# Convolution of a projected pair moved by one step, between z and the second dt matmul, with double-buffered shifted copies

**Profile.** How to read it: one execution, slowest core, us unless ns; L and a number is a source line. 1 busy time by engine, 2 the same in 40 slices (tenths; PEclk the granted TensorE clock), 3 DMA queues, 4 the chain that set the end, 5 groups by cost and what they waited for, 6 DMA issues and landing times.

```text
span 1865.4 us, 23175 instructions; the slowest of 8 cores (1846.9 to 1865.4 us)
## 1 busy us (share of the span) xinstructions
PE 1748.2 (94%) x8600; PEld 796.0 (43%) x8600; DVE 709.8 (38%) x1053; ACT 475.1 (25%) x595; POOL 211.5 (11%) x235
## 2 busy tenths in 40 slices
PE   4978988989889999999999889989999999999998
PEld 2433433434334444444444344444444444444444
DVE  4357476475683214123133353163332141231111
ACT  2356165263451102112012011241222021120110
POOL 3624244143130000000000100000000000000000
PEclk9999999999999999999999999999999999999999
DMA  8874456566536620021110832143452210211101
GB/s 257 173 137 104 114 119 125 144 133 138 179 79 204 219 91 29 31 77 46 46 68 24 177 127 81 32 173 125 152 184 83 90 35 31 72 46 46 46 1 57
DMA packets 56493, 190.85 MB, mean 102 GB/s; under 512 B 8223, under 2 KB 8479, under 8 KB 54080
## 3 DMA queue, kind: packets, MB, share of 16 engines
q1 hardware_dynamic: 42528, 129.19, 21.5%
q0 software_dynamic: 5792, 31.79, 10.8%
q10 hardware_dynamic: 8064, 28.38, 3.9%
HBM read 174.92 MB, written 52.43 MB: 122 GB/s over the span
## 4 chain that ended last, share of the span: by engine, by line
PE 78%; DVE 7%; DMA 5%; issue 4%; ACT 3%; DVEq 2%; SPq 1%; ACTq 0%
PE ps_s L582 35%; PE ps_s L684 16%; PE ps_s L557 5%; PE ps_s L453 4%; PE ps_s L799 3%; PE ps_s L728 3%; PE ps_s L717 3%; PE ps_s L757 3%; DMA shf<-xcr 2%; DMA ar<-xs 2%; DVE th L1039 2%; PE ps_s L493 1%; DVE bns L984 1%; PE ps_s L505 1%; DVE ub L1051 1%
## 5 line engine op out<-in xcount | busy, mean ns | idle before, releaser
L582 PE MATMUL ps_s<-xnt,wgu 128*128 128x512 bf16 x3072 | 672.7, 381 | 2.1 <-DVE ar L1244 2.1
L582 PEld LDWEIGHTS ps_s<-xnt,wgu 128*128 128x128 bf16 x3072 | 300.6, 98 | 365.7 <-issue 11.1
L684 PE MATMUL ps_s<-wd,hsb 128*128 128x512 bf16 x1536 | 334.4, 380 | 0.5 <-DVE xr L1146 0.5
L863 ACT ACTIVATE gs<-ps_s 128x512 f32<-128x512 f32 x192 | 114.6, 597 | 763.4 <-PE ps_s L582 763.1
L1074 DVE TENSOR_TENSOR hsb<-gs,ps_s 128x512 bf16<-128x512 f32 x192 | 131.9, 687 | 452.7 <-ACT gs L863 452.4
L453 PE MATMUL ps_s<-xnt,win 128*128 128x512 bf16 x1024 | 239.6, 388 | 2.7 <-DVE win L1018 1.4
L684 PEld LDWEIGHTS ps_s<-wd,hsb 128*128 128x128 bf16 x1536 | 150.5, 98 | 182.5 <-issue 2.5
L453 PEld LDWEIGHTS ps_s<-xnt,win 128*128 128x128 bf16 x1024 | 97.2, 100 | 129.9 <-issue 27.3
L1146 DVE SCALAR_TENSOR_TENSOR xr<-ps_s,xr 128x512 f32<-128x512 f32 x64 | 41.2, 686 | 253.0 <-PE ps_s L684 253.0
L557 PE MATMUL ps_s<-wout,yb 128*128 128x512 bf16 x512 | 114.1, 383 | 2.7 <-ACT xcr L825 2.7
L1051 DVE TENSOR_TENSOR_SCAN ub<-th,carry,ub 128x512 f32<-128x512 f32 x64 | 78.7, 1271 | 26.1 <-ACT th L855 24.1
(11 more groups left out here) (113 smaller groups left out, 1248.1 us busy)
## 6 DMA issues: line engine op xcount, KB each, us to landing
xr<-xs SPq DMA_DIRECT2D x56, 512.0 KB, 3.3
wgu<-wgu_c SPq DMA_DIRECT2D x48, 512.0 KB, 11.9
xt<-x SPq DMA_DIRECT2D x26, 512.0 KB, 7.1
shf<-xcr SPq DMA_DIRECT2D x96, 128.8 KB, 2.9
wgu_c<-wgu_i POOLq DMA_DIRECT2D x24, 512.0 KB, 6.3
wd<-wd_c SPq DMA_DIRECT2D x48, 256.0 KB, 6.9
win_stage<-w_in SPq DMA_DIRECT2D x8, 1024.0 KB, 14.6
xs<-xt SPq DMA_DIRECT2D x16, 512.0 KB, 3.6
```

What stands on the lines that cost most here:

```text
L582: i = e.matmul(psb[2 * (hi % 2) + gu], wgu[hi][:, col:col + P], fxnt[c % 2][:, dj * 512:(dj + 1) * 512], start=(dj == 0), stop=(dj == ND - 1))
L684: i = e.matmul(psb[4 + 2 * (tt % 2) + half], hsb[hi][:, tt * P:(tt + 1) * P], wd[hi][:, half * 512:(half + 1) * 512], start=(hi == 0), sto ...
L863: e.activation(gs[hi % 2][:], psb[2 * (hi % 2)], AF.Silu, scale=1.0 / 127.0).then_inc(f_silu, 1)
```

**Starting point.**

| | before |
|---|---|
| median of the runs | 1865.78 us |
| profiled execution: its time / span of its slowest core | 1866.98 / 1865.4 us |
| spans of the 8 cores | 1846.9 to 1865.4 us |
| busy share TensorE / VectorE / ScalarE / GpSimd | 94% / 38% / 25% / 11% |
| first layer | about the first 595 us of the span |
| ScalarE, mean of one (L843 tanh, 512 wide; a table load) | 600 ns; 1283 ns |

**Computes.**

```python
def mamba(x):                              # one sequence: 2048 x 1024, D_INNER = 2048
    xc, z = split(x @ W_in)
    u  = silu(causal_depthwise_conv4(xc, conv_w))
    dt_raw, B_raw = split(u @ W_x)         # 16 + 16 columns
    dt = clip(softplus(dt_raw @ W_dt + b_dt), 1e-4, 1)
    ub = u * (B_raw @ W_Bp)
    h[t] = h[t-1] * (1 - dt[t]) + ub[t]    # scan over time
    return ((h + D_param * u) * silu(z)) @ W_out
x = x + mamba(ln(x))
x = x + ffn(ln(x))                         # int weights / 127, hidden 3072
x = x + attention(ln(x))                   # causal, one head
x = x + ffn(ln(x))                         # the same weights
```

**Modification.** The copies shf get two buffers, the weights dg go down to one. On TensorE the convolution of chunk k+1 goes from the end of a step to between z and the second dt matmul, and one pair further behind its projection: conv(n+6) in step n, from p = 2, the last two behind the loop. On ScalarE the copy of xc goes from the end of a step to behind the first tanh. The output projection's second tile uses banks 4 and 5. At the start all four x tiles go in line on SyncE's queue with the weights behind them and no wait between; GpSimd's small loads come later, and ScalarE has an early Sqrt.

```diff
 # TensorE
                     z_pair(n)
+                if k + 1 < NKM and p >= 2:
+                    conv(n + 6)
                 dt_b(n, 1)
                 if k + 1 < NKM:
                     if n:
                         xc_pair(n + 8)
-                    if p >= 1:
-                        conv(n + 7)
...
+            if k + 1 < NKM:
+                conv(8 * k + 14)
             m_transpose(k + 2, 0)
             m_transpose(k + 2, 1)
             out_proj(k, 0, 0, 14)
...
-                    i = e.matmul(psb[2 * (tt % 2) + half],
+                    i = e.matmul(psb[OB[tt] + half],          # OB = (0, 4, 0, 2)
 # ScalarE
             th_out(n, 0)
-            if k + 1 < NKM and p >= 2:
-                u_out(n + 6)
+            if k + 1 < NKM and p >= 1:
+                xc_out(n + 7)
+            if k + 1 < NKM and p >= 3:
+                u_out(n + 5)
             z_out(n)
             th_out(n, 1)
             decay(n)
...
-            else:
+            elif p == 7:
                 xc_out(n + 8)
-                if p == 7:
-                    u_out(n + 7)
-                    u_out(n + 8)
+                for i in range(6, 9):
+                    u_out(n + i)
...
-        for tt in range(2):
-            e.dma_start(xt[tt][:], x_ext[tt * P:(tt + 1) * P, :]).then_inc(d_x[tt], 16)
...
+        e.activation(fsd[:, 4:8], eps[:], AF.Sqrt, bias=eps[:, 0:1])
 # SyncE
-        for tt in range(2, 4):
+        for tt in range(4):
             e.dma_start(xt[tt][:], x_ext[tt * P:(tt + 1) * P, :]).then_inc(d_x[tt], 16)
-        e.dma_start(dpar[:], d_par[:]).then_inc(d_const, 16)
-        for tt in range(2):
-            e.wait_ge(d_x[tt], 16)
...
         def shifts(n):
-            e.wait_ge(m_diag, n + 1)
+            e.wait_ge(m_halo, n + 1)
             e.wait_ge(m_xcev, n + 1)
-            e.wait_ge(m_cv, n)
+            e.wait_ge(m_cv, max(8, n - 1))
...
-                if p in (4, 7):
-                    for tt in range(2 * (p // 7), 2 * (p // 7) + 2):
+                if p in (5, 7):
+                    for tt in range(p - 5, p - 3):
 # GpSimd
             if n + 8 < NPAIR:
-                taps(n + 8)
+                head(n + 8)
...
+            if n + 8 < NPAIR:
+                if n % 8:
+                    taps(n + 7)
+                if n % 8 == 7:
+                    taps(n + 8)
             gated(n)
```

More of the change, by code:

```diff
@@ L28 @@
 NPAIR = NKM * 8
-CG = 2
-CW = P // CG
+CW = 64
+XB = 4 + TCM
+XC = 2 * XB
+RC = XC - 2
 TCF = 512
@@ L85, in build_nc @@
     mask = sb("mask_s", BASE + 256, 128, F32)
+    convg = sb("convg", BASE + 256, 64, F32)
+    whg = sb("whg", BASE + 512, 128, BF16)
     convw = sb("convw", BASE + 768, 64, F32)
@@ L120, in build_nc @@
     diag = [sb(f"diag{i}", F0 + 163840 + i * 4096, 2048, BF16) for i in range(2)]
[L122 to L130, removed]
+    shx = sb("shx", F0 + 163840, 4 * RC + XC, BF16)
+    shf = [shx[:, i * 2 * RC:(i + 1) * 2 * RC] for i in range(2)]
+    dg = sb("dg", F0 + 174144, 16 * CW, BF16)
+    xcr = [shx[:, 4 * RC:4 * RC + XC], sb("xcr1", F0 + 207424, XC, BF16)[:, :]]
+    fold = sb("fold_s", F0 + 209504, CW, BF16)
     sz = [sb(f"sz{i}", F0 + 176192 + i * 2048, 1024, BF16) for i in range(2)]
@@ L175, in build_nc @@
                                            S("d_wout"))
-    d_taps, d_shf = S("d_taps"), S("d_shf")
+    d_taps, d_shf = S("d_taps"), [S("d_shf0"), S("d_shf1")]
     d_win = [S(f"d_win{i}") for i in range(4)]
@@ L201, in build_nc @@
                                                S("m_y"), S("m_res"))
-    m_diag, m_g = S("m_diag"), S("m_g")
+    m_halo, m_diag, m_g = S("m_halo"), S("m_diag"), S("m_g")
     f_mv, f_sd, f_xn, f_tr, f_xnt = S("f_mv"), S("f_sd"), S("f_xn"), S("f_tr"), S("f_xnt")
@@ L215, in build_nc, with shifted @@
     a_ptr, a_ptev, a_av, a_x3 = S("a_ptr"), S("a_ptev"), S("a_av"), S("a_x3")
+    OB = (0, 4, 0, 2)
+    def shifted(n):
+        return 16 * 4 * (n // 2 - 3)
     ptg = [sum((q + 8) // 8 for q in range(qi)) for qi in range(NT + 1)]
@@ L318, in sp_program @@
             e.dma_start(win_stage[g % 4][:], w_in[g * P:(g + 1) * P, :]).then_inc(d_win[g % 4], 16)
-        e.dma_start(mask[:], mask_e[:]).then_inc(d_mask, 16)
         e.dma_start(convg[:], conv_wg[:]).then_inc(d_taps, 16)
@@ L323, in shifts @@
         def shifts(n):
-            e.wait_ge(m_diag, n + 1)
+            e.wait_ge(m_halo, n + 1)
             e.wait_ge(m_xcev, n + 1)
-            e.wait_ge(m_cv, n)
[L328 to L332, removed]
+            e.wait_ge(m_cv, max(8, n - 1))
+            for t in range(2):
+                for g in range(2):
+                    e.dma_start(shf[n % 2][t * CW:(t + 1) * CW, g * RC:(g + 1) * RC],
                                 xcr[n % 2][g * CW:(g + 1) * CW, 1 + t:1 + t + RC]
-                                ).then_inc(d_shf, 16)
+                                ).then_inc(d_shf[n % 2], 16)
         for k in range(NKM):
@@ L379, in sp_program @@
             load_down(0, hi)
+        e.dma_start(mask[:], mask_e[:]).then_inc(d_mask, 16)
         for tt in range(4):
@@ L477, in z_pair @@
                 e.wait_ge(m_xnt, 8)
+            if p == 0 and k >= 1:
+                e.wait_ge(m_res, 4 * (k - 1) + 2)
             in_proj(k, 8 + p, 4).then_inc(m_zmm, 1)
@@ L492, in conv @@
                             col = ((half * 2 + hl) * 4 + j) * P
+                            x0 = half * XB + 1 + j
                             i = e.matmul(psb[2 + half], diag[n % 2][:, col:col + P],
-                                         xcr[n % 2][:, half * 516 + 1 + j:half * 516 + 1 + j + TCM],
+                                         xcr[n % 2][:, x0:x0 + TCM],
                                          start=(hl == 0 and j == 0), stop=(hl == 1 and j == 3))
             else:
-                e.wait_ge(d_shf, 16 * CG * CG * (n - 7))
-                npass = 4 // CG
+                e.wait_ge(d_shf[n % 2], shifted(n))
                 for half in range(2):
                     for hl in range(2):
[L501 to L504, removed]
+                        for q in range(2):
+                            for g in range(2):
+                                col = (half * 8 + hl * 4 + q * 2 + g) * CW
+                                x0 = g * RC + half * XB + q * 2
                                 i = e.matmul(psb[2 + half][g * CW:(g + 1) * CW, :],
-                                             dg[n % 2][:, col:col + CW], shf[:, x0:x0 + TCM],
-                                             start=(hl == 0 and q == 0),
-                                             stop=(hl == 1 and q == npass - 1))
+                                             dg[:, col:col + CW], shf[n % 2][:, x0:x0 + TCM],
+                                             start=(hl == 0 and q == 0), stop=(hl == 1 and q == 1))
             i.then_inc(m_cv, 1)
@@ L542, in out_proj @@
                     e.wait_ge(d_wout, 16 * 4)
[L543 to L546, removed]
+                if tt == 0:
+                    if k + 1 < NKM:
+                        e.wait_ge(m_xcev, 8 * k + 16)
+                    else:
+                        e.wait_ge(f_h, 7)
                 elif tt == 1:
+                    e.wait_ge(m_xnt, 4 * (k + 2) + 4)
+                elif tt == 2:
+                    e.wait_ge(m_res, 4 * k + 1)
+                elif k + 1 < NKM:
                     e.wait_ge(m_u, 8 * k + 16)
[L549 to L552, removed]
+                else:
+                    e.wait_ge(f_h, 8)
             for ci in range(c0, c1):
@@ L822, in xc_out @@
                 else:
-                    e.wait_ge(d_shf, 16 * CG * CG * (n - 9))
-                e.wait_ge(m_diag, n)
-            e.copy(blocks(xcr[n % 2][:], 4, 516, 2, TCM), ps_s[:, 0:1024]).then_inc(m_xcev, 1)
+                    e.wait_ge(d_shf[n % 2], shifted(n - 2))
+                e.wait_ge(m_halo, n)
+            e.copy(blocks(xcr[n % 2], 4, XB, 2, TCM), ps_s[:, 0:1024]).then_inc(m_xcev, 1)
         def u_out(n):
@@ L864, in gate_out @@
                          ).then_inc(f_silu, 1)
-        for tt in range(2):
-            e.dma_start(xt[tt][:], x_ext[tt * P:(tt + 1) * P, :]).then_inc(d_x[tt], 16)
         e.dma_start(ident[:], ident_e[:]).then_inc(d_const, 16)
+        e.dma_start(dpar[:], d_par[:]).then_inc(d_const, 16)
         e.dma_start(convw[:], conv_wt[:]).then_inc(d_const, 16)
         e.wait_ge(m_init, 1)
+        e.activation(fsd[:, 4:8], eps[:], AF.Sqrt, bias=eps[:, 0:1])
         for g in range(2):
@@ L1068, in m_residual @@
                 part = xt[tt][:, half * 512:(half + 1) * 512]
-                i = e.tensor_add(part, part, psb[2 * (tt % 2) + half])
+                i = e.tensor_add(part, part, psb[OB[tt] + half])
             i.then_inc(m_res, 1)
@@ L1273, in dve_program @@
         for i in range(2):
-            e.memset(xcr[i][:, 516:517], 0.0)
+            e.memset(xcr[i][:, XB:XB + 1], 0.0)
         e.memset(xp[0:32, :], 1.0).then_inc(m_init, 1)
@@ L1350, in dve_program @@
```

(35 more changed lines are left out.)

**Predicted.** In the first three chunks a closed chain of near 11.8 us a step was taken to bound beside TensorE, returning the recovered wait. Output projections +12, chunks 0 and 2 -7, start -3: +2 us, forecast 1868 us, range 1843 to 1890.

**Effect.** Run time went up by 1.6%.

| | before | after |
|---|---|---|
| median of the runs | 1865.44 us | 1895.82 us |
| ratio, with its 95% interval | | 1.0164 [1.0146, 1.0182] |
| profiled execution: its time / span of its slowest core | 1866.98 / 1865.4 us | 1898.56 / 1897.0 us |
| spans of the 8 cores | 1846.9 to 1865.4 us | 1866.2 to 1897.0 us |

The kernel became slower by 30 us.

A forecast was written before the change was run, and what follows sets the result against it.

The forecast's parts named there:

- this loop: First three chunks, one second dt matmul to the next: a closed chain of 11.6 us, near 11.8 with hand-overs.
- the recovered wait: First three chunks: the 23.0 us the convolution waited for its shifted copies, said to come back as a wait for u.
- some 4 us later: Behind each chunk's loop: the next convolution waits for the same silu, delaying the output projection in three chunks, +12 us.
- 3 us for the start: At the start, with x in line: a win of perhaps 3 us.
- one short step of 8 and six of 11.8 give 79 us, against 78.6: Chunk 1, second dt matmul of pair 0 to that of pair 7: 79 us forecast, 78.6 us measured before.
- the 7 us that the forecast let chunks 0 and 2 win: Chunks 0 and 2, a few us longer than chunk 1 before, were to win more: -7 us in all.
- the 11.8: Chain: dt matmul 0.38, tanh 0.60, clip to decay 4.8, table load and tanh 1.88, copy 1.00, silu alike, convolution 1.92.
- strongest way to slower: TensorE idles before 18 convolutions; each at 3.56 us, with some slowed projections, adds 18 x 1.64 + 8: 1905 us.

**Why the time went up by 30 us when no change was forecast.**

**The main cause.** The change put the convolution ahead of the second dt matmul, while ScalarE took the convolution before it out of PSUM only behind the decay of the step before, a tanh and a copy; and that decay depends on the second dt matmul of the step before. That closed a loop over three engines: dt matmul on TensorE, clip on VectorE, Ln, tanh, copy and silu on ScalarE, then the convolution and the next dt matmul on TensorE. TensorE waited 50.7 us in 17 waits for that silu in the slowest core, where it had waited 23.0 for shifted copies before. With the silu alone moved ahead of the decay, all these waits vanished and the kernel took 1852 us, 0.9939 [0.9917, 0.9960] of before, instead of 1.0164. With the convolution alone put back behind the xc projection, the one run in which no core's clock was lowered took 1863.0 us.

**What the forecast had right.** It named this loop with its links in order, and said that the recovered wait would come back as a wait for u. It said that the output projection behind each chunk would start some 4 us later: from the last second dt matmul of chunk 1 to its output projection 8.2 us became 13.2, so 5. It said 3 us for the start: 4.3.

**The step that failed** is the size of the loop: "one short step of 8 and six of 11.8 give 79 us, against 78.6". The steps run from one second dt matmul to the next. The seven steps of chunk 1 took 85.4 us in the slowest core (239.49 to 324.87), of which that step of 8 took 7.8 and the six 77.6, 12.9 each. With it fell the 7 us that the forecast let chunks 0 and 2 win: they lost 12.5 and 12.3. Three things were missing in the 11.8:

- The clip was taken at 2.37 us, as one chain of before showed it. It is not one length: 0.7 us alone, up to 3.2 beside GpSimd's weight product, which the change puts behind the convolution and so next to the clip (in the slowest core it started 0.75 us behind the clip's start and ended 0.55 us ahead of its end). With such clips in it, the forecast's own 11.8 becomes 10.1 or 12.6 (an estimate: 11.8 less 2.37, plus 0.7 or 3.2); the last two steps of chunk 1 took 10.2 to 10.3 us each in four cores and 12.8 and more in the four others, and the slowest core sets the time. With that product cut to one sixteenth the ratio was 1.0043, so this was about 23 of the 30 us.
- The Sqrt of the layer norm with its table load, 1.6 us together (277.74 to 279.33 in chunk 1), stands in the loop once a chunk. The step that it fell into took 15.6 us in chunk 1, the longest.
- Some convolutions ran slow behind their waits (2.8 to 3.6 us in place of 1.92). The forecast named that as its strongest way to slower and priced it at 30 us for all 18; the convolutions' busy time rose by 10.8, from 53.5 to 64.3, as their lines on the pages of before and after show:

```profile
L505 PE MATMUL ps_s<-shf,dg 128*64 128x512 bf16 x384 | 53.5, 427 | 23.2 <-DMA shf<-xcr 23.0
L512 PE MATMUL ps_s<-shx,dg 128*64 128x512 bf16 x384 | 64.3, 493 | 62.1 <-ACT u L846 50.7
```

A loop with most clips at 0.7 leaves the kernel at 1.0043, near the 1868 us forecast: the price of the whole loop was about right with the collision away, the price of what happens inside it was not. Part of that is luck: core 1, one of the four with last steps of 10.2 to 10.3, took the forecast 79 us for the seven steps of chunk 1, but in steps of 7.8, 10.3, 14.2, 15.1, 11.1, 10.3 and 10.2, not one of 8 and six of 11.8.

**What the trace showed beforehand.** The clip's mean over the first layer, 1.9 us, beside single ones of 0.7 and 2.4, was in the trace of before, and the diff put GpSimd's product behind the convolution. A link whose length already varied from 0.7 to 2.4 us went into the sum of a loop with one value.

**What the change itself was worth.** With the silu moved, the three chunks took 371.5 us in place of 382.3 before. So the rest of the change does pay, 10.8 us in the chunks and 4 at the start, once the loop is open; how much of it comes from the two buffers of copies and how much from the later convolution was not tried. The clips were still long then, 2.0 to 2.4 us for 16 of the 24 in the slowest core, but no convolution waited for a silu behind them. With the convolution alone put back behind the xc projection the chunks took 379.3 us in a core that took 396.3 with the change. With the silu moved, what TensorE waits for in the first layer, apart from the layer norm at the start (22.0 us), is mixed: the tanh (15.4), copies that come late (15.4), the product ub (8.4) and GpSimd's weights (5.5); which of them would give most was not tried.

**What to carry to other kernels.**

When an instruction is moved ahead on an in-order engine, follow what it waits for back until the chain leaves that engine, and look whether it returns to an instruction that now stands behind the move: if so the step can't be shorter than the sum of the chain, however little the engines are busy. Here moving the consumer that frees the buffer (the silu out of PSUM) ahead of what its engine waits for opened the loop. Take each link at its longest in the neighbourhood that the change gives it: the slowest core sets the time, and here it was one that kept the longest.

**What the runs showed of the hardware.**

The same clip, 128x1024 in fp32, took 0.69 us with no product of GpSimd beside it and up to 3.22 us with one. In the three chunks of the slowest core 20 of the 24 clips were still running when such a product ended, be it the weight product or the output product, and each of them ended 0.54 to 0.56 us behind it: a weight product in chunk 1 that ran from 299.57 to 301.48 fell into a clip that ran from 298.82 to 302.03. The Trainium skill says in "SBUF — State Buffer", section "Who interferes with whom", that VectorE's two-port operations and GpSimd share a port pair as a lock and that the other side blocks for the whole instruction. The added lengths agree with that. Its sentence that whoever issues first gets the pair agrees with one row: in chunk 1 a clip started at 249.28, 0.05 us ahead of GpSimd's output product, and took 0.68 us, while the product took 2.62 us in place of the usual 2.12. The clip at 298.82 doesn't settle it: its record starts 0.75 us ahead of the weight product's, but GpSimd's DMA issues (298.52 to 299.55) had begun before it.

Eight cores with the same program fell into two kinds, four of each by their wait for u, with last steps of chunk 1 of 10.2 to 10.3 us in one kind and 12.8 and more in the other. Spans differed by 31 us (1866.2 to 1897.0) at granted clocks of 0.973 to 0.978; between cores 1 and 5 the three chunks make 22 us of the difference (396.3 and 418.5).

In chunk 1 of the slowest core a convolution behind a wait of 1.35 us took 1.92 us, one behind 3.79 us took 3.33, and of two behind 3.09 us one took 1.92 and the other 3.62; why these two differ is not shown. The granted clock of the three chunks was 0.95 to 0.97 before and 0.93 to 0.94 after; at the start, where it is 1.00, that is the 2.4 GHz level throughout.
